# Second-layer experts gated by their sums, with down products on rounded halves after the 44th pair, and large loads issued at other times

### What is the reference?

```python
def _L1_ffn_ref(x, router_w, router_b, w1, w2):      # E = 8 experts, F = 512, TOP_K = 2
    probs = jax.nn.softmax(x @ router_w + router_b, axis=-1)
    top_v, top_i = jax.lax.top_k(probs, TOP_K)
    gates = jnp.sum(jax.nn.one_hot(top_i, E + 1, dtype=x.dtype) * top_v[..., None], axis=-2)
    h = jax.nn.gelu(jnp.einsum('btd,edf->ebtf', x, w1), approximate=False)
    y = jnp.einsum('ebtf,efd->ebtd', h, w2)
    return jnp.einsum('bte,ebtd->btd', gates[..., :E], y) + gates[..., E:] * x
...
h = _layernorm(x, axis=-1) * (1 + ca) + sa
x = x + ga * _L0_attn_ref(h, ...)      # softmax attention, 16 heads of width 8
h = _layernorm(x, axis=-1) * (1 + cb) + sb
x = x + gb * _L0_ffn_ref(h, ...)       # 64 experts of width 88 and a shared one, SiLU gate
...
x = x + ga * _L1_attn_ref(h, ...)      # 16 heads, delta rule, a scan
h = _layernorm(x, axis=-1) * (1 + cb) + sb
x = x + gb * _L1_ffn_ref(h, ...)
```

### Which lines change?

In the second layer's experts two tiles form a pair: two PSUM banks, one GELU of double width straight into SBUF, without the gate. The down product goes to a bank of its own for each expert, and VectorE multiplies the finished sum by the gate and adds it to a sum in SBUF. Up to the 44th of the 128 pairs (chunks 0 and 1, and 12 pairs of chunk 2) the down product stays one product in full fp32. From there on ScalarE takes the GELU a second time, rounded to fp32r, VectorE subtracts the two for the low part, and the down product is three products of rounded parts; the down weights are split in chunk 2. The lag between up and down products is two pairs instead of three tiles. In the attention the feature-major input is loaded at the start, ahead of the bounces, and the small weights from the other queue ahead of it; the two large weight loads go from the attention to the routing stage. Some semaphores of the set-up are merged, and the up weights are split earlier and in pairs.

```diff
@@ -101,41 +98,36 @@
         sp.dma_start(T["x_tm"][:, 0:first], A["x_tm"][:, 0:first]).then_inc(self.x_in[0], 16)
         sp.dma_start(self.w_in[:], A["w_qk"]).then_inc(self.w_in_done, 16)
         sp.dma_start(self.b_in[:], A["b_qk"]).then_inc(self.w_in_done, 16)
-        sp.dma_start(T["ident"][:], A["ident"]).then_inc(self.w_loaded, 16)
+        for dst, src in ((T["ident"][:], A["ident"]), (T["w_v"][:], A["w_v"]), (T["w_fc"][:], A["w_fc"]),
+                         (T["bv_col"][:], A["b_v"]), (T["bfc_col"][:], A["b_fc"]), (T["ident_bf"][:], A["ident_bf"]),
+                         (T["bo_col"][:], A["b_o"])):
+            sp.dma_start(dst, src).then_inc(self.w_loaded, 16)
         sp.dma_start(T["x_tm"][:, first:], A["x_tm"][:, first:]).then_inc(self.x_in[1], 16)
+        sp.dma_start(T["x_fm"][:], A["x_fm"]).then_inc(T["x_fm_in"], 16)
     def sync_late(self, sp, n):
         T, A = self.T, self.A
-        if n == -2:
-            sp.dma_start(T["x_fm"][:], A["x_fm"]).then_inc(T["x_fm_in"], 16)
-        if n == 0:
-            sp.dma_start(T["w_gu"][:, WG:WU], A["wg"]).then_inc(T["ffn0_loaded"], 16)
-        if n == 1:
-            sp.dma_start(T["w_gu"][:, WU:WD], A["wu"]).then_inc(T["ffn0_loaded"], 16)
         if n == 2:
...
             for name in EARLY_LOADS:
...
-        for dst, src in ((T["w_v"][:], A["w_v"]), (T["w_fc"][:], A["w_fc"]), (T["bv_col"][:], A["b_v"]),
-                         (T["bfc_col"][:], A["b_fc"]), (T["ident_bf"][:], A["ident_bf"]), (T["bo_col"][:], A["b_o"])):
-            act.dma_start(dst, src).then_inc(self.w_loaded, 16)
-        act.dma_start(self.wmod[:, 1, :], A["wmod"][:, 1, :]).then_inc(self.wmod_in[1], 16)
...
             routed = ROUTED_TILES * D
+            sp.dma_start(T["w_gu"][:, WG:WU], A["wg"]).then_inc(T["ffn0_loaded"], 16)
+            sp.dma_start(T["w_gu"][:, WU:WD], A["wu"]).then_inc(T["ffn0_loaded"], 16)
             sp.dma_start(T["w_d"][:, 0:routed], A["wd"]).then_inc(T["ffn0_loaded"], 16)
...
-LAG1 = 3
-RING1 = 4
+PAIRS1 = T1 // 2
+EXPERT_PAIRS = F1T // 2
+LAG1 = 2
+HALVES = 2 * PAIRS1 + 12
+def in_halves(k, p):
+    return PAIRS1 * k + p >= HALVES
+def w2_turn(p):
+    return (p - HALVES) % PAIRS1
...
+        acc, term = gu[:, 0, :], gu[:, 1, :]
+        m_full = hm[:].rearrange("p s c -> p (s c)").rearrange("p (b c) -> p b c", b=2)
+        m_high = ring[:].rearrange("p (b c) -> p b c", b=2)
+        m_low = T["sel_buf_r"][:].rearrange("p (b c) -> p b c", b=2)
...
+        UP1, EB = ((0, 1), (2, 3)), (UB[2], ACC)
...
+            def down1(c, p, k):
+                e, at = p // EXPERT_PAIRS, p % 2
+                if in_halves(k, p):
+                    pe.wait_ge(m_low_done, PAIRS1 * c + p + 1 - HALVES)
+                else:
+                    pe.wait_ge(gelu_done, PAIRS1 * c + p + 1)
+                if p % EXPERT_PAIRS == 0:
+                    if k > 0 or e >= 2:
+                        pe.wait_ge(term_done, NE1 * c + e - 1)
+                    elif e == 1:
+                        pe.wait_ge(x_new, CHUNKS)
+                if in_halves(k, p) and k <= 3:
+                    pe.wait_ge(w2l_done, w2_turn(p) + 1)
+                for i in range(2):
+                    j = 2 * p + i
+                    x = slice(CHUNK * i, CHUNK * (i + 1))
+                    if in_halves(k, p):
+                        mm = three(ps[:, EB[e % 2], :], part(w2_high(j)), part(w2_low(j)), m_high[:, at, x], m_low[:, at, x],
+                                   first=(j % F1T == 0), last=(j % F1T == F1T - 1))
                     else:
...
+                        mm = pe.matmul(ps[:, EB[e % 2], :], weights_at(T, w2_low(j), P), m_full[:, at, x],
+                                       start=(j % F1T == 0), stop=(j % F1T == F1T - 1))
+                mm.then_inc(down1_done, 1)
+            def up1(c, p, k):
+                if p == 0:
                     pe.wait_ge(hl_done, CHUNKS + c + 1)
                 if k == 0:
...
+                    pe.wait_ge(w1l_done, p + 1)
+                    if p == 0:
+                        pe.wait_ge(silu_done, HT * CHUNKS)
+                    if p == 1:
+                        pe.wait_ge(hm_done, HT * CHUNKS)
+                if k > 0 or p >= 2:
+                    pe.wait_ge(gelu_done, PAIRS1 * c + p - 1)
+                for i in range(2):
+                    j = 2 * p + i
+                    mm = three(ps[:, UP1[p % 2][i], :], part(w1_high(j)), part(w1_low(j)), h_hi[:], h_lo[:])
+                mm.then_inc(up1_done, 1)
             def block1(c, k):
...
+                for p in range(PAIRS1):
+                    if k < PEELED1:
+                        beside(c, 2 * p, jobs)
+                        beside(c, 2 * p + 1, jobs)
+                    if k == 0 and p == 0:
+                        for j in range(HT - LAG, HT):
+                            down(CHUNKS - 1, j, CHUNKS)
+                    up1(c, p, k)
+                    if p >= LAG1:
+                        down1(c, p - LAG1, k)
                     elif k > 0:
...
+                        down1(c - 1, PAIRS1 - LAG1 + p, k - 1 if k < PEELED1 else k)
...
+            def w2_highs(p):
+                a(pair_r(w2_high(2 * p)), pair(w2_low(2 * p)), ACT.Copy).then_inc(w2h_done, 1)
...
+            def gelus(n, p, k, first=False):
+                banks = ps[:, UP1[p % 2][0]:UP1[p % 2][1] + 1, :].rearrange("p b c -> p (b c)")
+                act.wait_ge(up1_done, n + 1)
+                if in_halves(k, p - 2):
+                    act.wait_ge(m_low_done, n - 1 - HALVES)
+                elif not first:
+                    act.wait_ge(down1_done, n - 1)
+                full = a(m_full[:, p % 2, :], banks, ACT.Gelu)
+                if in_halves(k, p):
+                    act.wait_ge(down1_done, n - 1)
+                    a(m_high[:, p % 2, :], banks, ACT.Gelu).then_inc(gelu_done, 1)
+                else:
+                    full.then_inc(gelu_done, 1)
...
+                    if k > 0 or i > 0:
+                        gelus(PAIRS1 * c + i - 1, (i - 1) % PAIRS1, k if i > 0 or k == PEELED1 else k - 1, k == 0 and i <= 2)
+                    if k == 2:
+                        w2_highs((i + HALVES) % PAIRS1)
...
+            def expert(n, m, e):
+                dve.wait_ge(down1_done, EXPERT_PAIRS * (n + 1))
+                dve.wait_ge(r1_in[e % RB_SLOTS], 16 * (NE1 // RB_SLOTS) * m + 16 * (e // RB_SLOTS + 1))
+                v.tensor_tensor(term, ps[:, EB[e % 2], :], rb[:, e % RB_SLOTS, :], ALU.mult).then_inc(term_done, 1)
+                dve.wait_ge(term_done, n + 1)
+                if e == 0:
+                    dve.wait_ge(nh_done, m + 1)
+                v.tensor_tensor(acc, acc, term, ALU.add).then_inc(summed, 1)
+                dve.wait_ge(summed, n + 1)
...
+            def m_lows(n, p):
+                dve.wait_ge(gelu_done, n + 1)
+                v.tensor_tensor(m_low[:, p % 2, :], m_full[:, p % 2, :], m_high[:, p % 2, :].bitcast(F32), ALU.subtract).then_inc(m_low_done, 1)
+            def w2_lows(p):
+                n = w2_turn(p)
+                dve.wait_ge(w2h_done, n + 1)
+                dve.wait_ge(down1_done, PAIRS1 * (1 if n < PAIRS1 - HALVES % PAIRS1 else 2) + p + 1)
+                v.tensor_tensor(pair_r(w2_low(2 * p)), pair(w2_low(2 * p)), pair_r(w2_high(2 * p)).bitcast(F32), ALU.subtract).then_inc(w2l_done, 1)
             def block1(c, k):
...
+                for i in range(PAIRS1):
+                    if i == 0 and k > 0:
                         h_low(CHUNKS + c, c)
...
+                    if in_halves(k, i - 1):
+                        m_lows(PAIRS1 * c + i - 1, (i - 1) % PAIRS1)
+                    if k == 2:
+                        w2_lows((i + HALVES) % PAIRS1)
                     if k == 0:
...
+                        if i + 3 < PAIRS1:
+                            low_of(w1_low, w1_high, w1h_done, w1l_done, i + 3)
+                    if i == 0 and k > 0:
+                        expert(NE1 * c - 2, c - 1, NE1 - 2)
+                    if i == 2 and k > 0:
+                        expert(NE1 * c - 1, c - 1, NE1 - 1)
                         result(c - 1)
-                    if j == 2 * LAG1:
+                    if i == 3:
                         dve.wait_ge(rn_in, 16 * c + 16)
-                        v.tensor_tensor(null, rb_null, cols(h_fm, c), ALU.mult).then_inc(nh_done, 1)
-                    beside(c, j, jobs) if k < PEELED1 else None
+                        if k > 0:
+                            dve.wait_ge(x_done, c)
+                        v.tensor_tensor(acc, rb_null, cols(h_fm, c), ALU.mult).then_inc(nh_done, 1)
+                    if i >= 4 and i % 2 == 0:
+                        expert(NE1 * c + i // 2 - 2, c, i // 2 - 2)
```

More of the change, by code:

```diff
@@ L117, in sync_late, with gpsimd @@
                 sp.dma_start(T[name][:], A[name]).then_inc(T["ffn0_loaded"], 16)
-    def gpsimd(self, pool):
-        pool.memset(self.one[:], 1.0).then_inc(self.one_set, 1)
```

(116 more changed lines are left out.)

66 lines of the change are left out of this document (19 added, 47 removed).

### Where does the old version spend its time?

One profiled execution on the slowest core, in us unless ns is written; L12 is line 12 of the kernel. 1 busy time (PEld: TensorE's weight loads), 2 busy tenths in 40 slices (PEclk: granted clock), 3 DMA queues, 4 the chain that ended last, 5 costly groups with the idle time before them and its releaser, 6 DMA issues.

```text
span 1900.9 us, 25463 instructions
## 1 busy us (share of the span) xinstructions
PE 1675.3 (88%) x7212; PEld 1044.0 (55%) x7212; DVE 1384.9 (73%) x2654; ACT 791.3 (42%) x1487; POOL 668.1 (35%) x607
## 2 busy tenths in 40 slices
PE   4789889851899998999999999999998999999999
PEld 2455555441665655656556566565565555555555
DVE  6677777558676696897987979979789678544444
ACT  2466766721433323424334243352433643433333
POOL 0011111100000392691955928639378077000000
PEclk9888998955999999999999999999999999999999
DMA  6653444010677777666666666666664111111110
GB/s 204 228 143 107 114 134 112 25 64 0 199 222 220 211 249 206 188 203 188 204 191 183 194 186 200 196 186 206 180 189 128 40 45 53 42 51 55 50 48 29
DMA packets 168252, 269.56 MB, mean 142 GB/s; under 512 B 23261, under 2 KB 61494, under 8 KB 164958
## 3 DMA queue, kind: packets, MB, share of 16 engines
q1 hardware_dynamic: 164679, 266.67, 46.8%
q10 hardware_dynamic: 1440, 1.10, 0.2%
q0 software_dynamic: 2048, 0.79, 0.2%
HBM read 233.85 MB, written 34.62 MB: 141 GB/s over the span
## 4 chain that ended last, share of the span: by engine, by line
PE 33%; DVE 13%; POOL 12%; issue 10%; DMA 4%; ACT 2%; SPq 1%; DVEq 0%; POOLq 0%; ACTq 0%
PE psum L1508 10%; POOL e_prod L1878 8%; PE psum L1401 6%; PE psum L1402 5%; PE psum L1403 5%; PE psum L1410 4%; DVE psum L1809 3%; POOL e_phi L1878 3%; DMA rw<-rw_fm 3%; DVE e_y L1690 2%; DVE e_hm L1812 2%; PE psum L1447 1%; DMA e_ring<-w_split 1%; DVE e_state L1764 1%; DVE e_vbar L1690 1%
## 5 line engine op out<-in xcount | busy, mean ns | idle before, releaser
L1633 ACT ACTIVATE e_gu<-psum 128x512 f32<-128x512 f32 (+1 forms) x368 | 219.3, 598 | 597.2 <-DVE e_hm L1812 316.3
L1401 PE MATMUL psum<-e_hhi,e_ring 128*128 128x512 f32 x704 | 432.7, 615 | 25.4 <-DMA e_ring<-w_split 7.8
L1410 PE MATMUL psum<-e_hm,w_d 128*128 128x512 f32 (+1 forms) x736 | 382.3, 601 | 15.3 <-DVE e_hm L1812 7.5
L1878 POOL TENSOR_TENSOR e_prod<-e_state,e_phi 128x512 f32<-128x512 f32 x256 | 353.5, 1420 | 2.4 <-POOL e_phi L1878 1.7
L1809 DVE TENSOR_TENSOR psum<-psum,rw 128x512 f32<-128x512 f32 x352 | 243.9, 693 | 121.4 <-PE psum L1403 95.4
L1846 DVE TENSOR_TENSOR e_hm<-psum,rw 128x512 f32<-128x512 f32 x256 | 174.7, 689 | 175.4 <-ACT psum L1658 174.5
L1402 PE MATMUL psum<-e_hhi,e_ring 128*128 128x512 f32 x704 | 279.6, 397 | 0.0
L1403 PE MATMUL psum<-e_hlo,e_ring 128*128 128x512 f32 x704 | 279.4, 397 | 0.0
L1812 DVE TENSOR_TENSOR e_hm<-psum,e_gu 128x512 f32<-128x512 f32 x352 | 243.5, 692 | 37.1 <-ACT e_gu L1633 12.9
L1508 PE MATMUL psum<-e_hm,w_gu 128*128 128x512 f32 x512 | 262.2, 597 | 6.6 <-DVE w_d L1827 5.4
L1658 ACT ACTIVATE psum<-psum 128x512 f32<-128x512 f32 x256 | 148.8, 582 | 251.5 <-PE psum L1403 236.7
(11 more groups left out here) (225 smaller groups left out, 2166.6 us busy)
## 6 DMA issues: line engine op xcount, KB each, us to landing
e_ring<-w_split SPq DMA_DIRECT2D x308, 256.0 KB, 3.9
rw<-rw_fm SPq DMA_DIRECT2D x192, 176.0 KB
qk_parts<-at_part SPq DMA_DIRECT2D x96, 192.0 KB, 2.8
rw<-gates_fm SPq DMA_DIRECT2D x72, 256.0 KB, 3.2
w_split<-e_ring SPq DMA_DIRECT2D x44, 256.0 KB, 3.2
rw<-rw_fm SPq DMA_DIRECT2D x64, 160.0 KB
at_qs<-qk_parts SPq DMA_DIRECT2D x16, 576.0 KB
at_ks<-qk_parts SPq DMA_DIRECT2D x16, 576.0 KB
```

What stands on the lines that cost most here:

```text
L1401: pe.matmul(out, w_hi, x_hi, start=first, stop=False)
L1410: mm = pe.matmul(ps[:, ACC, :], weights_at(T, WD + P * j, P)[0:rows(j), :], hm[0:rows(j), slot(j), :], start=(j == 0), stop=(j == HT - 1))
L1633: a(act_g[0:r, j % 2, :], ps[0:r, GB[j % 2], :], ACT.Silu).then_inc(silu_done, 1)
L1878: ins = tt(out[:, at], x[:, at], y[:, at], op)
```

### What were the times without the change?

| what | value |
|---|---|
| median of 3 runs | 1897.21 us (1897.1 to 1898.57) |
| profiled execution, its own time | 1902.71 us |
| its span in the trace | 1900.9 us |
| TensorE matmul busy | 1675.3 us (88%), 7212 instructions |
| VectorE busy | 1384.9 us (73%) |
| ScalarE busy | 791.3 us (42%) |
| GpSimd busy | 668.1 us (35%) |
| mean granted TensorE clock | 0.951 |

### What did the forecast say?

TensorE was taken to bound the second layer's expert stage. Halves 30 + gate 3 - last chain 3 + loads 11 = 41 us gave 1856 us, range 1842 to 1874 us.

### Did it help?

The edit saved 2.7% of the run time.

The changed kernel takes 1845.84 us (median of 4 runs, 1844.77 to 1851.8) against 1897.27 us before: a ratio of 0.9734, 95% interval 0.9712 to 0.9755, or 51 us less. The profiled execution took 1851.8 us, its span is 1850.0 us.

A forecast was written before the change was run, and what follows sets the result against it.

The forecast's parts named there:

- Rounded halves: Second layer's experts from the 44th pair: three rounded products replace one fp32 down product, 0.18 us a tile, about 30 us.
- The step from row to tile: Second layer's experts: three rounded products, 0.69 us, for one full fp32 down product, about 0.86 us, in each 1.55 us tile.
- the new work hides everywhere: Second layer's experts: ScalarE's and VectorE's added work per pair stays under TensorE's 2.75 us; a two-pair lag covers the chain.
- The gate off the path: Second layer up to the 44th pair: gate leaves the GELU-to-down-product path, VectorE loses about half its gating; 3 us gained.
- The loads: Attention: moving 2.9 MB loads to routing and loading feature-major input earlier returns some 11 of 18.5 us of TensorE waits.
- A longer last chain: Kernel end: the longer chain behind the last pair costs some 3 us, cancelling the gate's gain.
- The opposite case: Second layer's experts: chain doesn't overlap across pairs, 3.6 instead of 3.1 us a pair, about 1928 us; slower had 0.06.

### Why the total came out near the forecast while its terms did not

**The cause.** The kernel became 51 us shorter (1897.3 to 1845.8 us) by three groups of changes, and the largest was forecast at next to nothing. The pairs with the gate on the expert's sum, behind the down product instead of ahead of it, are the first: with all down products in full fp32, the second layer's experts took 426.8 us for 449.4 us before, 22.6 us less, 20.6 us of it in chunks 0 to 3. The moved loads are the second: the routing began 19.8 us earlier in the trace after than in the trace before, and putting back each half of the loads alone cost 12 and 7 us. The rounded halves (three products of rounded parts in the place of one full fp32 down product) are the third: without them the kernel took 0.9795 of the time before, with them 0.9734, 12 us, and in the traces 10.6 us (426.8 to 416.2 us). In the traces 22.6, 19.8 and 10.6 us, less 2.1 us by which the routing and the first layer's experts were longer, make the 50.9 us between the spans. By the times alone the price of each half of the loads is known to plus or minus 6 us, that of the halves to 9 us.

**Rounded halves, forecast at 30 us: mis-sized, 12 us net.** The step from row to tile held: three products of 0.23 us in the place of one of 0.86 us, and a tile went from 1.55 to 1.385 us. Chunks 4 to 6 took 45.1 us with halves and 50.1 us without, 5.0 us each or 0.16 us a tile, near the 0.18 us of the forecast (whose own figures, 0.86 and 0.69 us, differ by 0.17 us). What failed is the assumption that the new work hides everywhere. At the end of chunk 2 and in chunk 3 the last jobs of the attention run beside it, and TensorE waited three times for 2.3 to 3.0 us, with a granted clock of 0.69 in the 5.5 us behind two of these waits. Twice VectorE's residual and normalisation stood behind the subtraction that waits for the second GELU; once the second GELU itself was late. The two late GELUs of chunk 3 stand behind loads of activation tables on ScalarE, four in that chunk, 1.28 us each; without halves the same loads made TensorE wait for nothing. Chunks 2 and 3 were 7 us longer than without halves, where the forecast had them some 7 us shorter (20 pairs, 40 tiles of 0.18 us). With the halves begun one chunk later, after those jobs, these three waits of 7.6 us were gone but for 1.7 us. The Trainium skill, in FP8 and Floating Point Precision, TensorE Precision Notes, gives a true fp32 product 4 passes through the array; this trace has 0.86 for 0.23 us, 3.7 times.

**The gate off the path, forecast at 3 us: 22.6 us together with the pairs.** The forecast counted the gate's busy time and gave it little, since VectorE was not full. But in the kernel before the gate stands in VectorE's queue behind the attention's jobs: the first GELU of chunk 0 was done at 1458.23 us, and its gate began at 1460.85 us, when the attention's state sum of 3.35 us was done. Of the 20.6 us in chunks 0 to 3, 12.7 us are in chunk 0, 4.7 us in chunk 3, and only 1.3 and 2.0 us in chunks 1 and 2. With pairs, full fp32 and the gate back ahead of the down product, chunk 0 took 6.0 us (a chunk that scatters by 2 us) and chunk 3 4.1 us longer than with the gate on the sums: about half of the 20.6 us is shown to be the gate. In chunks 1 and 2 that kernel lost 18 and 12 us, and these were longer than in the kernel before (71.7 and 64.4 us for 54.9 and 54.6 us). Its gate read both factors from SBUF and took a mean of 1.23 and 0.99 us beside a busy GpSimd, where the gate of the kernel before, which reads PSUM, took 0.69 us throughout; so these two chunks don't show what the gate had cost before. Where no attention job runs, in chunks 4 to 6, the place of the gate made no difference (50.1 us in both, 51.3 us before), so this price can't be read from the steady stretch that the forecast used. The earlier split of the up weights isn't the reason by itself: with the split late, chunk 0 stayed at 60.9 us for 60.6 us. How the other 10 us divide between pairs, GELUs of double width and VectorE's lighter load stays open.

**The loads, forecast at 11 us: 20 us up to the routing in the traces.** The mechanism held: TensorE's waits of 12.5 and 6.0 us for the bounces fell to 1.3 and 1.9 us, and the routing stage, at no transfer before in its middle, took in the two loads of 2.9 MB with about 1 us (94.6 us for 93.7 us to the first layer's experts). The forecast gave back only part of those waits and left out the start, where TensorE waited 5.9 us for the last of the small weights; the first bounce went out at 18.5 instead of 23.0 us. The two loads of 2.9 MB put back alone cost 12 us and brought back a wait of 12.4 us. The input and the small weights put back alone brought back waits of 5.8 and 6.0 us; their 7 us is of the size of its uncertainty.

**The end of the kernel.** A longer last chain was forecast at 3 us, and so it came, though not from the halves. Against the kernel before, chunks 4 to 6 are 6.2 us shorter each and the last chunk 3.1 us, so the end lost 3.1 us. Without halves it had lost 2.9 us of this already (1.2 us gained in each of chunks 4 to 6, 1.7 us lost in the last chunk): the pairs cost it, as the last chunk was no shorter with the gate back in the path (60.2 us for 59.9 us), and the second GELU and the subtraction 0.3 us more.

**The opposite case.** That the chain of GELUs, subtraction and product would not overlap, at 3.6 us a pair, did not come: a pair took 2.77 us in the steady chunks.

In the traces the halves came out some 19 us short, the gate and the last chain, which the forecast set against each other, 22.6 us over, and the loads with what followed them 6.7 us over. That 51 us stands so near the forecast 41 us is luck: the misses cancelled.

### What carries over to other kernels?

Ask of an operation in the path not how long it is, but what it stands behind in its engine's queue: with the gate back in the path, at 0.69 to 0.73 us an operation, two chunks with other jobs on its engine took 4 and 6 us longer, and chunks without such jobs not at all. For the same reason a longer chain that hides in the steady stretch has to be priced again where other jobs share its engines, loads of activation tables among them; start it after them. Bulk loads belong in a stage whose DMA row reads 0 or 1, not beside small transfers that someone waits for.

### What did the hardware show that was not expected?

A doubled GELU of 1024 columns takes 1.026 us for 0.582 us at 512, and a subtraction of 1024 columns 1.225 us where two of 512 would be 1.38 us: wider instructions saved 0.14 to 0.16 us each.

A product of two SBUF operands of 512 columns on VectorE took 0.69 us while GpSimd was idle and a mean of 1.23 us in a chunk in which GpSimd was busy for 54.0 of 71.6 us; the same product with one operand from PSUM took 0.68 us in the kernel before with GpSimd busy for 45.5 of 55.0 us.

The stalls cost more than their length. Chunk 3 took 55.7 us with halves, chunk 4 45.1 us; the attention's last jobs make up 1.6 us of that by the run without halves (51.7 and 50.1 us) and the idle TensorE 5.4 us, which leaves some 3.6 us for the slower clock behind the stalls (two stretches of 5.5 us at 0.69 for 1.00 lose 3.4 us). TensorE's granted clock was 1.00 in the 5.5 us in which it stood still for half the time and 0.69 in the next 5.5 us, where it was busy throughout; rounded products started 0.43 us apart there up to 1617.6 us and 0.23 us apart from 1617.9 us on. The Trainium skill says in TensorE: Matmul & The Clock Gate, What's actually happening, that recent activity sets the array's clock to 1.2 or 2.4 GHz; these windows agree, as 0.69 is a stretch in part at the lower level.
